# Mixture-of-experts results: scattered to their tokens' rows after each tile, then loaded with plain loads, where 16 gathers stood behind the last tile

## The diff under test

Each row of `xs_dram` grows by two columns (1024 to 1032 bytes): twice the token's number, and its first choice of expert. They travel with the row through the scatter and the gather; unfilled rows carry numbers behind the last token. When a tile has been transposed, VectorE makes from the two columns the row of `y_dram` for each of its 128 results, 2 x token + (0 or 1). GpSimd scatters `ysb` there, tile by tile, behind a wait for the scatter before; SyncE's stores of `ysb` are gone. The gathers of tiles run six ahead in program order, and wait until VectorE has read the transposed tile, no more for TensorE alone. `y_dram` then holds both results of a token side by side: SyncE loads each token tile's 256 KB with one plain DMA once the last two scatters have landed. The end is taken in three parts of 3, 3 and 2 token tiles, sums and statistics of a part following each other, and the normalization of a part behind the statistics of the next. Shorter declarations are left out here; the rest of the diff is:

```diff
@@ -24,6 +24,8 @@
 NTILE = (NTOK * TOPK + E * (P - 1)) // P
+DX = D + 2
+FINAL = (range(0, 3), range(3, 6), range(6, 8))
 LAMBDA_INIT = 0.8 - 0.6 * math.exp(-0.3 * 12)
...
@@ -366,7 +368,7 @@
              (f"xnb{x}", [P, TT, D]), (f"nT{x}", [P, DT, T])],
-            [(f"P3{x}", [P, 2, 2, 384]), (f"PT3{x}", [P, 2, 384]), (f"xn2{x}", [P, TT, D]), (f"hb{x}", [P, TT, D])])
+            [(f"P3{x}", [P, 2, 2, 384]), (f"PT3{x}", [P, 2, 384]), (f"xn2{x}", [P, TT, DX]), (f"hb{x}", [P, TT, D])])
...
@@ -472,9 +474,9 @@
-        xs_dram = nc.dram_tensor("xs_dram", (E * CAP, D), F32, kind="Internal").ap()
-        y_dram = nc.dram_tensor("y_dram", (NTILE * P, D), F32, kind="Internal").ap()
-        zrow = sb("zrow", [P, D])
+        xs_dram = nc.dram_tensor("xs_dram", (E * CAP, DX), F32, kind="Internal").ap()
+        y_dram = nc.dram_tensor("y_dram", (NTOK * TOPK + 2 * P, D), F32, kind="Internal").ap()
+        zrow = sb("zrow", [P, DX])
         trib = sb("trib", [P, P], BF16)
...
@@ -674,14 +675,15 @@
             sp.wait_ge(zrow_made, 1)
-            sp.dma_start(xs_dram.rearrange("(p n) d -> p n d", p=P), zrow[:].unsqueeze(1).broadcast_to([P, E * CAP // P, D]))\
+            sp.dma_start(xs_dram.rearrange("(p n) d -> p n d", p=P), zrow[:].unsqueeze(1).broadcast_to([P, E * CAP // P, DX]))\
                 .then_inc(zeroed, 16)
...
-            for i in range(NTILE):
-                sp.wait_ge(y_ready, i + 1)
-                sp.dma_start(y_dram[i * P:(i + 1) * P, :], ysb[:, i % 2, :]).then_inc(y_stored[i % 2], 16)
+            for i in (NTILE - 2, NTILE - 1):
+                sp.wait_ge(y_stored[i % 2], 16 * (i // 2 + 1))
+            for t in range(NT):
+                sp.dma_start(yg[:, t, :, :], y_dram[2 * P * t:2 * P * (t + 1), :].rearrange("(p j) d -> p j d", j=TOPK)).then_inc(ld_yg[t], 16)
             for t in range(NT):
...
@@ -1335,6 +1338,8 @@
                 link(v.tensor_copy(tixf[:, t0:t1, :], tix[:, t0:t1, 0:TOPK]))
+                v.tensor_copy(bk(b).xn2[:, :, D:D + 1], tok2[:, t0:t1].unsqueeze(2))
+                v.tensor_copy(bk(b).xn2[:, :, D + 1:DX], tixf[:, t0:t1, 0:1])
                 for j in range(TOPK):
...
@@ -1355,10 +1360,7 @@
                 v.tensor_copy(slot[:, :, t0:t1], slotf[:, :, t0:t1]).then_inc(slots_made, 1)
-                ins = v.tensor_copy(rank[:, t0:t1, :], o[:, 0:TT, :])
-                if b == B - 1:
-                    ins = v.tensor_copy(total[:], o[:, TT, :])
-                empty(ins, name)
+                empty(v.tensor_copy(total[:], o[:, TT if b == B - 1 else TT - 1, :]), name)
...
@@ -1373,15 +1375,10 @@
                 v.tensor_copy(etab[:], tile_e[:])
+                v.tensor_copy(owner[:], tile_e[:])
                 link(v.scalar_tensor_tensor(out=tile_e[:], in0=tile_e[:], scalar=float(CAP), in1=tile_row[:], op0=ALU.mult, op1=ALU.add))
...
                 v.tensor_copy(gidx[:], tile_f[:]).then_inc(tables_made, 1)
-
-            def result_slots():
-                link(v.tensor_tensor(origin[:], upto[:], tiles[:], ALU.subtract))
-                link(v.scalar_tensor_tensor(out=place8[:], in0=spread(origin[:], NT), scalar=float(P), in1=rank[:], op0=ALU.mult, op1=ALU.add))
-                pick(0, NT)
-                v.tensor_copy(yslot[:], slotf[:]).then_inc(yslots_made, 1)
...
@@ -1442,16 +1439,18 @@
             def columns(i):
+
                 dve.wait_ge(xe_filled, i + 1)
...
                     dve.wait_ge(W_filled, i - 1)
+                v.scalar_tensor_tensor(out=yslot[:, i:i + 1], in0=xg[:, i % 4, D + 1:DX], scalar=owner[:, i:i + 1], in1=xg[:, i % 4, D:D + 1],
+                                       op0=ALU.not_equal, op1=ALU.add)
                 for k in range(DT):
...
             columns(1)
-            result_slots()
             weights()
...
@@ -1462,27 +1461,26 @@
+            def finish(n):
+                dve.wait_ge(fin_rstd, n + 1)
+                for t in FINAL[n]:
+                    v.tensor_scalar(acc[:, t, :], acc[:, t, :], mvF[:, t, 0:1], rstdF[:, t:t + 1], ALU.subtract, ALU.mult).then_inc(fin_ready, 1)
+
             dve.wait_ge(acc_ready, B)
-            for t in range(NT):
-                dve.wait_ge(ld_yg[t], 16 * TOPK)
-                for j in range(TOPK):
-                    link(v.scalar_tensor_tensor(out=acc[:, t, :], in0=yg[:, t, j, :], scalar=wgt[:, j, t:t + 1], in1=acc[:, t, :],
-                                                op0=ALU.mult, op1=ALU.add))
-
-            halves = [range(NT // 2), range(NT // 2, NT)]
-            for half in halves:
-                for t in half:
-                    ins = v.bn_stats(bstF[:, t, :], acc[:, t, :])
-                link(ins)
-                for t in half:
+            for n, part in enumerate(FINAL):
+                for t in part:
+                    dve.wait_ge(ld_yg[t], 16)
+                    for j in range(TOPK):
+                        link(v.scalar_tensor_tensor(out=acc[:, t, :], in0=yg[:, t, j, :], scalar=wgt[:, j, t:t + 1], in1=acc[:, t, :],
+                                                    op0=ALU.mult, op1=ALU.add))
+                    link(v.bn_stats(bstF[:, t, :], acc[:, t, :]))
                     ins = v.bn_aggr(mvF[:, t, :], bstF[:, t, :])
                 link(ins)
-                v.tensor_scalar(varF[:, half.start:half.stop], mvF[:, half.start:half.stop, 1], EPS, None, ALU.add).then_inc(fin_var, 1)
-            for n, half in enumerate(halves):
-                dve.wait_ge(fin_rstd, n + 1)
-                for t in half:
-                    v.tensor_scalar(acc[:, t, :], acc[:, t, :], mvF[:, t, 0:1], rstdF[:, t:t + 1],
-                                    ALU.subtract, ALU.mult).then_inc(fin_ready, 1)
+                own = slice(part[0], part[-1] + 1)
+                v.tensor_scalar(varF[:, own], mvF[:, own, 1], EPS, None, ALU.add).then_inc(fin_var, 1)
+                if n:
+                    finish(n - 1)
+            finish(len(FINAL) - 1)
...
@@ -1675,8 +1673,9 @@
             p_.memset(nhF[:], -0.5).then_inc(pool_step, 1)
-            p_.memset(zrow[:], 0.0).then_inc(zrow_made, 1)
             p_.memset(onesb[:], 1.0)
+            p_.memset(zrow[:, 0:D], 0.0)
+            p_.iota(zrow[:, D:DX], [[0, 2]], base=NTOK * TOPK, channel_multiplier=1, allow_small_or_imprecise_dtypes=True).then_inc(zrow_made, 1)
             pool.wait_ge(pool_step, 1)
...
@@ -1691,6 +1690,7 @@
             p_.iota(full8[:], [[P, E]], base=0, channel_multiplier=0, allow_small_or_imprecise_dtypes=True).then_inc(pool_step, 1)
+            p_.iota(tok2[:], [[2 * P, NT]], base=0, channel_multiplier=2, allow_small_or_imprecise_dtypes=True)
             p_.iota(tile_no[:], [[1, NTILE]], base=0, channel_multiplier=0, allow_small_or_imprecise_dtypes=True)
...
@@ -1757,21 +1757,31 @@
             pool.wait_ge(scattered, 16 * TOPK * NT)
-            for i in range(NTILE):
+            def gather(i):
                 if i > 3:
-                    pool.wait_ge(xe_filled, i - 3)
+                    pool.wait_ge(xe_ready, i - 3)
                 p_.indirect_dma_start(xg[:, i % 4, :], None, xs_dram[:, :], bass.IndirectOffsetOnAxis(ap=gidx[:, i:i + 1], axis=0))\
...
-            pool.wait_ge(yslots_made, 1)
-            for i in (NTILE - 2, NTILE - 1):
-                pool.wait_ge(y_stored[i % 2], 16 * (i // 2 + 1))
-            for t in range(NT):
-                for j in range(TOPK):
-                    p_.indirect_dma_start(yg[:, t, j, :], None, y_dram[:, :], bass.IndirectOffsetOnAxis(ap=yslot[:, j, t:t + 1], axis=0))\
-                        .then_inc(ld_yg[t], 16)
-            for n in range(2):
-                half = slice(n * NT // 2, (n + 1) * NT // 2)
+            def send_home(i):
+
+                pool.wait_ge(y_ready, i + 1)
+                if i:
+                    pool.wait_ge(y_stored[(i - 1) % 2], 16 * ((i + 1) // 2))
+                p_.indirect_dma_start(y_dram[:, :], bass.IndirectOffsetOnAxis(ap=yslot[:, i:i + 1], axis=0), ysb[:, i % 2, :], None)\
+                    .then_inc(y_stored[i % 2], 16)
+
+            for i in range(6):
+                gather(i)
+            for i in range(NTILE):
+                if i + 6 < NTILE:
+                    gather(i + 6)
+                if i > 1:
+                    send_home(i - 2)
+            send_home(NTILE - 2)
+            send_home(NTILE - 1)
+            for n, part in enumerate(FINAL):
+                half = slice(part[0], part[-1] + 1)
                 pool.wait_ge(fin_var, n + 1)
```

More of the change, by code:

```diff
@@ L444, in decoder_kernel @@
         over_x = gap("overX", FRONT_SIZE)
-        after = [("yg", [P, NT, TOPK, D]), gap("gapQ", 4096), ("xg", [P, 4, D]), ("sil", [P, 2, F]), ("hid", [P, 2, F]), ("ysb", [P, 2, D]),
+        after = [("yg", [P, NT, TOPK, D]), gap("gapQ", 4096), ("xg", [P, 4, DX]), ("sil", [P, 2, F]), ("hid", [P, 2, F]), ("ysb", [P, 2, D]),
                  gap("gapN", 2048), ("hT", [P, 2, F]), ("xeT", [P, 2, DT * P])]
@@ L492, in decoder_kernel @@
         slot = sb("slot", [P, TOPK, NT], U32)
```

(11 more changed lines are left out.)

## What the kernel has to compute

```python
def moe(x, gate_w, w1, w3, w2):               # xt: 1024 tokens x 256; 8 experts, width 512, TOPK = 2
    xt = x.reshape(b * s, d)
    logits = xt @ gate_w
    topv, topi = jax.lax.top_k(logits, TOPK)
    probs = jax.nn.softmax(topv, axis=-1)
    w = jnp.zeros_like(logits)
    for kk in range(TOPK):
        w = w + jax.nn.one_hot(topi[:, kk], E, dtype=logits.dtype) * probs[:, kk:kk + 1]
    out = jnp.zeros_like(xt)
    for e in range(E):
        h = jax.nn.silu(xt @ w1[e]) * (xt @ w3[e])
        out = out + w[:, e:e + 1] * (h @ w2[e])
...
    h = hidden_states + attn_out
    out = h + moe(rmsnorm(h, norm2_w), gate_w, w1, w3, w2)
...
    x = _layernorm(x + _L0_ffn_ref(x, ...), axis=-1)
```

## The kernel as it stood

| what | before |
|---|---|
| time, median of 3 runs | 923.95 us |
| the profiled execution: time; its span | 922.22 us; 920.5 us |
| TensorE busy over the span | 737.9 us (80%) |
| GpSimd busy over the span | 270.1 us (29%) |
| first gather of an expert tile (`xg`) | at 743.25 us |
| last gather of an expert tile | at 844.0 us |
| last copy to `ysb` | at 884.91 us |
| gathers of results (`yg`): first and last issue | at 887.75 and 906.53 us |
| output stores, issued | from 914.69 us on, 3.82 us in all for 8 |
| store of a tile to `y_dram`, 128 KB: issue to landing | 1.7 us |
| output store, 128 KB: issue to landing | 1.8 us |
| plain load of 256 KB (`xsX`, `xTsX`): issue to landing | 2.6 and 2.7 us |
| plain load of 2048 KB (`wq`): issue to landing | 10.2 us |

### Profiler output for the unedited kernel

One profiled execution on the slowest core, in us unless ns is written; L12 is line 12 of the kernel. 1 busy time (PEld: TensorE's weight loads), 2 busy tenths in 40 slices (PEclk: granted clock), 3 DMA queues, 4 the chain that ended last, 5 costly groups with the idle time before them and its releaser, 6 DMA issues.

```text
span 920.5 us, 12096 instructions
## 1 busy us (share of the span) xinstructions
PE 737.9 (80%) x4431; PEld 473.7 (51%) x4431; DVE 443.7 (48%) x1020; ACT 320.2 (35%) x672; POOL 270.1 (29%) x280
## 2 busy tenths in 40 slices
PE   3769888985877999787899966988897659999940
PEld 1524333354533557645455655777786526666620
DVE  5597665547674346687543433544533232222115
ACT  1275434523314663212566211546430012222210
POOL 5130000027322234117533133456523041111034
PEclk8899899996888999988899986899997869999985
DMA  9500003200000000000000014000043211111023
GB/s 309 176 15 2 8 3 140 92 2 23 6 3 1 3 2 1 12 1 26 1 4 2 1 64 141 24 1 1 1 136 120 110 64 46 46 45 42 23 63 97
DMA packets 33081, 42.70 MB, mean 46 GB/s; under 512 B 3872, under 2 KB 26016, under 8 KB 32768
## 3 DMA queue, kind: packets, MB, share of 16 engines
q1 hardware_dynamic: 30240, 34.36, 11.1%
q0 software_dynamic: 2640, 7.21, 2.5%
q10 hardware_dynamic: 144, 0.36, 0.1%
HBM read 26.98 MB, written 14.55 MB: 45 GB/s over the span
## 4 chain that ended last, share of the span: by engine, by line
PE 58%; DVE 19%; POOL 9%; ACT 7%; issue 5%; DMA 2%; POOLq 0%; DVEq 0%; SPq 0%; ACTq 0%
PE psS L1038 9%; DVE negmX L1140 5%; PE psK L1056 4%; PE psK L958 3%; PE psK L904 3%; PE psA L811 3%; PE psS L760 2%; PE psS L705 2%; PE psS L958 2%; ACT P3Y L1613 2%; PE psS L757 2%; PE psK L941 2%; POOL yg L1771 2%; PE psA L958 2%; PE psS L799 1%
## 5 line engine op out<-in xcount | busy, mean ns | idle before, releaser
L1038 PE MATMUL psS<-ew,xeT 128*128 x184 | 84.3, 602 | 0.6 <-issue 0.6
L1140 DVE TENSOR_REDUCE negmX<-psS 128x4 f32<-128x1024 f32 (+1 forms) x62 | 73.6, 1217 | 9.5 <-PE psS L760 8.9
L1538 ACT ACTIVATE PTX<-psS 128x1024 f32<-128x1024 f32 x66 | 65.9, 1042 | 25.2 <-PE psS L786 24.3
L1729 POOL TENSOR_TENSOR rbY<-rbY,rope3s 128x512 f32<-128x512 f32 x30 | 38.2, 1275 | 93.7 <-ACT rbY L1601 93.7
L1461 DVE TENSOR_TENSOR hid<-sil,psS 128x512 f32<-128x512 f32 x23 | 15.8, 687 | 101.3 <-PE psS L1038 96.4
L1737 POOL TENSOR_TENSOR rc3Y<-sm3Y,neg 128x4 f32<-128x4 f32 x24 | 24.3, 1014 | 129.8 <-ACT P3Y L1613 129.8
L1038 PEld LDWEIGHTS psS<-ew,xeT 128*128 128x128 f32 x184 | 35.4, 194 | 35.9 <-issue 34.9
L1613 ACT ACTIVATE P3Y<-psK,mx3Y 128x128 f32<-128x128 f32 x76 | 31.0, 420 | 53.8 <-DVE mx3Y L1310 53.8
L904 PE MATMUL psK<-nTY,wq 128*128 128x256 f32 x168 | 49.4, 447 | 0.0
L1717 POOL TENSOR_TENSOR rstd<-var,neghalf 128x2 f32<-128x2 f32 x8 | 5.6, 706 | 142.9 <-DVE var L1208 142.7
L1763 POOL DMA_INDIRECT xg<-xs_dram,gidx x23 | 21.8, 949 | 82.1 <-PE psA L1025 78.7
(11 more groups left out here) (449 smaller groups left out, 1700.1 us busy)
## 6 DMA issues: line engine op xcount, KB each, us to landing
ew<-in_e SPq DMA_DIRECT2D x24, 512.0 KB, 7.2
xs_dram<-zrow SPq DMA_DIRECT2D x1, 8192.0 KB, 26.5
y_dram<-ysb SPq DMA_DIRECT2D x23, 128.0 KB, 1.7
wq<-in_w3q SPq DMA_DIRECT2D x1, 2048.0 KB, 10.2
wo<-in_w3o SPq DMA_DIRECT2D x1, 2048.0 KB, 8.2
out<-acc SPq DMA_DIRECT2D x8, 128.0 KB, 1.8
xTsX<-in_xT SPq DMA_DIRECT2D x3, 256.0 KB, 2.7
xsX<-in_x SPq DMA_DIRECT2D x3, 256.0 KB, 2.6
```

The source lines that it names most:

```text
L1038: last = mm(psS[:, i % 2, lo // 2:lo // 2 + F], xeT[:, i % 2, k * P:(k + 1) * P], w[:, lo + k * F:lo + (k + 1) * F], start=(k == 0), stop= ...
L1140: empty(v.tensor_reduce(fr(b).negm[:, half, t, :, s, j:j + pairs], two(banks.of(name)).rearrange("p (a j k) -> p a j k", a=2, j=pairs), AX ...
L1538: empty(a_.activation(F.PT[:, (3 * g + c) % PTN, :], two(banks.of(name)), ACT.Exp, scale=HD1 ** -0.5), name)
L1729: p_.tensor_tensor(S.rb[:, i], S.rb[:, i], rope3s[:, 1, :].unsqueeze(1).broadcast_to([P, 2, T]), ALU.mult)\
```

## Measured

Faster: a run takes 0.68% less time than it did.

The changed kernel takes 913.13 us (median of 13 runs, 910.52 to 919.10); beside them the kernel before took 920.31 us (median of 13, 916.84 to 926.27). The ratio is 0.9932, with a 95% interval of 0.9913 to 0.9951: 6.3 us less (920.31 x 0.0068), between 4.5 and 8.0. The single profiled executions lie further apart, 908.8 against 920.5 us of span. How much of that difference is due to the change has to be taken apart first.

The account below looks back on a forecast made before the run. TensorE sets the expert stage's pace, unchanged; the gain comes from the tail, where VectorE paces the loads' sums. The tail removes 8.5 us, some 0.3 goes to side costs: 923.95 less 8.2, 915.8 us; 8 times in 10 between 912.0 and 920.0.

Parts of the forecast that it names:

- The cause: Tail: the gain must come from here, where 16 gathers at about 1.25 us each carry the last sum to 910.36.
- The stage keeps its pace: Expert stage: a second indirect DMA per tile fits in GpSimd's 4.87 us idle time; no change in the stage itself.
- The way in which the time could have ended on the other side: Expert stage: delayed tile gathers make TensorE wait about 0.7 us in most tiles, 16 us, giving 931 us; slower: 0.04.
- The chain of the last three scatters: Tail: scatters chained by landing, 3.2 us each; the last lands at about 890.1, some 2.4 us later than the store.
- VectorE paces the end: Tail, after the first load (893): 1.5 us for each of 8 tiles, 905; two three-tile normalizations, 2.1 us: 907.2.
- Behind the last statistics: Tail, after 907.2: variance, power (1.24 us) and the last two normalizations bring 909.5.
- Behind the last normalization: End of the span: from 909.5, the last store brings 912.0.
- The sum of the end: Whole tail: ends at 912.0, which removes 8.5 us of the 920.5 us span.
- The side costs: Gate and row width: the two copies in the gate and the wider rows take some 0.3 us.

## Afterwards

### Why the prediction was right

The forecast was 8.2 us less than 923.95, 915.8 us, with a range of 912 to 920, and faster at 0.86. Measured are 913.13 us and, beside the kernel before on the same chips, 6.3 us less (4.5 to 8.0). Direction and mechanism hold, and the time lies in the range. The gain itself was forecast somewhat too large: 8.2 us stand just above the measured interval. The time came out below the forecast all the same, because the kernel before, of which three runs had given 923.95 us, took 920.31 in 13; that part is luck. The main cause of the measured gain is that 16 gathers issued one by one behind the last tile gave way to eight plain loads. Point by point:

- **The cause.** The 16 gathers of results stood behind the last tile, and GpSimd issued one every 1.25 us, from 887.75 to 906.53. With eight gathers in place of 16 (the second choice's results left out) the stretch from the start of the last copy to `ysb` to the end was 10.15 us shorter, 25.4 us in place of 35.6. Scattering each tile and loading with plain DMAs, with everything else at the end as it had been, took 9.0 us off the same stretch, a ratio of 0.9905 (0.9879 to 0.9931). The eight plain loads were all issued in 3.67 us.
- **The stage keeps its pace.** It was said that a second indirect DMA for each tile fits in GpSimd's idle time, and that VectorE's new 128x1 operation is hidden. From the end of the first tile's matmuls to the last copy to `ysb` it is 130.99 us in the kernel before, in the changed one and in all four variants that were traced. Only in the first tile is the new operation not hidden; it costs 0.1 us there. The way in which the time could have ended on the other side, TensorE waiting 0.7 us in most tiles, did not happen. (23 times 0.7 us on top of 915.8 is 931.9 us, where 931 was written.)
- **The chain of the last three scatters.** Each of them waits until the one before has landed. Forecast: the last lands 5.2 us behind the start of the last copy (890.1 less 884.91), and the first sum starts at 8.1. Measured: the first load is issued at 4.66 us and the first sum starts at 7.39 us, half a microsecond later than with store and gather (6.89). The term that was too long is the last of the three steps, taken as 3.2 us like the others: two took 3.13 and 3.14 us, but the last, which ends at SyncE's load and not at another issue of GpSimd, only 2.65 us (2.66 and 2.67 in two further traces). With the wait for the scatter before taken out, the first load was issued 1.35 us sooner.
- **VectorE paces the end.** Forecast were 14.2 us from the first sum to the last statistics: 8 token tiles at 1.5 us and two normalizations of three tiles. Measured are 14.1 us (888.12 to 902.19), with 1.6 us for a tile and only one normalization in between. So two errors of about 1.1 us cancelled, by luck. The order was read wrongly: the second part's normalization stands behind the last statistics.
- **Behind the last statistics.** The second part's normalization ran beside the last power, and 2.0 us led from the last statistics to the end of the last normalization (2.3 forecast).
- **Behind the last normalization.** This is the term with the largest error: 2.5 us were counted to the end of the span, and it took 4.6 (904.16 to 908.8). The kernel before already took 3.4 us there, so 0.9 of the 2.1 could have been read from its trace. The last output store landed 2.5 us behind its issue (1.8 before), and SyncE's last wait, for TensorE's queue, took 1.4 us (0.4 before); against these, SyncE issued its last store 0.5 us sooner behind the end of the normalization. Why the landing and the last wait were longer, no run shows.
- **The sum of the end.** In all the stretch from the last copy to `ysb` was 28.1 us and not 27.1: a gain of 7.5 and not 8.5. The first sum was 0.7 us early, the last two terms together 1.8 us late, and the rest nearly even.
- **The side costs.** 0.3 us were set for the two copies at the gate and the wider rows. Measured from VectorE's last cast of the scatter's row numbers to the first matmul of the experts: 12.9 to 13.0 us in three traces with rows of 1024 bytes, 13.45 to 13.75 in three with 1032, 0.6 us more. The two copies at the gate add 0.14 us ahead of that (from the cast of the choices to the next comparison 0.35 us, 0.21 before). So the term was mis-sized, 0.8 us where 0.3 were taken. The end's 7.5 less 0.8 make 6.7 us, and the measured interval of 4.5 to 8.0 holds them.

Two things the forecast did not see. First, it summed the end in its new order and did not ask what that order alone brings. With the gathers kept, the new order moved the kernel before by a ratio of 0.998 (0.9955 to 1.0005), 1.8 us in the trace: the first reciprocal square root stands on GpSimd behind the 16 gathers (it ran at 903.90, and VectorE waited 2.2 us for it). With the plain loads in place it gave nothing: 28.1 us from last copy to end with it and 26.6 without, each from one trace. Of these 1.5 us, 0.7 are VectorE's, which sums, takes statistics and normalizes in 16.0 us in place of 15.3. Another 0.7 come behind the last normalization, where 4.6 us pass with the new order and 4.0 without; with the gathers kept it was 4.1 against 3.4. There too the last wait for TensorE's queue was longer with the new order (1.4 and 1.6 us against 0.9 and 0.4). Second, the two profiled executions differ by 11.7 us, 6.15 of them before the experts' part starts. Six traces spread by 8.6 us at that point, without regard to the change.

### What to carry to other kernels

A row of small indirect DMAs behind the last tile cost its number times the issuing engine's pace (16 at 1.25 us), not its bytes: eight plain loads of the same bytes were issued in 3.67 us. If the addresses are known earlier, scatter each result as it is made, in the engine's idle time, and leave plain loads for the end. Before reordering work to fill the gaps of a bottleneck, ask which engine makes the operands: here one small operation, queued in program order behind the gathers, held VectorE for 2.2 us, and the new order brought half of what was expected. When a span differs, cut both traces at instants ahead of the change and behind it, and look at how far other traces spread there, before giving the change the difference.

### What the runs showed of the hardware

Rows of 1032 bytes instead of 1024 made the filling of `xs_dram` slower by two thirds. The changed kernel's row of the page's DMA issues (KB each, median us to landing) and a DMA view of the stretch from 8 to 60 us:

```profile
xs_dram<-zrow SPq DMA_DIRECT2D x1, 8256.0 KB, 44.0
```

```profile
DMA packets 9909, 9.89 MB, mean 190 GB/s; under 512 B 490, under 2 KB 9778, under 8 KB 9906
...
q1 hardware_dynamic: 9906, 9.85, 87.7%
```

Before, 8192 KB took 26.5 us, with nearly the same number of packets (9894) and 54.8% of the engines' time: 317 against 192 GB/s over the whole transfer (KB as 1024 bytes: 8.39 MB in 26.5 us, 8.45 MB in 44.0). The traces of the other kernels agree: 26.2 and 26.4 us with 1024 bytes, 44.6 and 43.2 with 1032. The rows are first written at 420 us, and no cost shows there; but a 256 KB load of `xTsX` issued at 48.6 us, beside the filling, landed after 4.5 us in place of 2.7 (5.0 and 3.5 in the two other kernels with 1032 bytes, 2.6 in the two others with 1024). The scatters of wide rows landed a little later too: GpSimd waited 2.44, 2.52 and 2.96 us for the last one in the three kernels with 1032 bytes, 2.22 and 2.23 in the three with 1024. The Trainium skill (DMA: Bandwidth & Descriptors, "How a descriptor splits into AXI transactions") says that a descriptor is split into pieces of 256 bytes and a leftover piece, and that a piece may be shorter when it is read but must start at a multiple of 256, so that a descriptor that starts elsewhere has its first piece begin at the multiple below. Applied to each row, the rule gives 5 pieces for 1032 bytes at any of these rows' starts (multiples of 8, if the tensor starts at a multiple of 256) and 4 for an aligned 1024, an estimate of 1.25 times; the direction agrees with the runs, and the measured 1.66 is more. No run here tried rows padded to another multiple of 256.

After an idle time of 11 to 12 us on TensorE, the first tile's eight matmuls took from 5.07 to 6.71 us, for work that takes 3.60 us in the next tile at a granted clock of 1.00. How much of them ran at the lower clock differed from trace to trace, in kernels whose work up to there is the same too (5.07, 5.21 and 6.68 us).
